# A decoder layer: loads, key blocks and selections in another order at the head, and other buffers for the last tile's experts

## What was changed

At the head, the expert weights are issued by SyncE after the first tile's loads and not by ScalarE; the constant of `sparsify` has a semaphore of its own and is loaded earlier, and VectorE waits for the other constants behind its first selection; ScalarE writes magnitudes ahead of raw values, and b_q4 later; the eight key blocks are made in parts of 4, 2 and 2 around the first two selections; TensorE turns queries and keys as soon as they are selected, without waiting for the values. At the end, the last tile's experts have an input and a hidden buffer each in the scores' buffer, their up-products alternate between two PSUM banks, all eight inputs are made in a row, and the second pair's products follow the first's at once; the deferred products of rows 0 to 7 come after the last gates' transpose.

```diff
+        wide = flat_S.rearrange("p (j e c n) -> p j e c n", j=2, e=NE, c=NC)
+        def x_in(f, e):
+            return x_in_pair[:, e % 2, :, :] if f < TILES - 1 else wide[:, 0, e, :, :]
+        def hid(f, e):
+            return hid_all[:, e % 2, :, :] if f < TILES - 1 else wide[:, 1, e, :, :]
+        def hid_g(f, e):
+            return hid_all[:, 2 + e % 2, :, :] if f < TILES - 1 else wide[:, 1, e, :, :]
+        def up_ps(f, e):
+            col = 512 if f < TILES - 1 or e // 2 % 2 == 0 else 0
+            return psC[:, col + e % 2 * D:col + (e % 2 + 1) * D]
...
-        gates_z = psC[:, 0:TWICE * FIRST].rearrange("p (e n) -> p e n", e=TWICE)
-        up_z = psC[:, 256:256 + TWICE * NC * FIRST].rearrange("p (e c n) -> p e c n", e=TWICE, c=NC)
+        gates_z = psPU[:, 512:512 + TWICE * FIRST].rearrange("p (e n) -> p e n", e=TWICE)
+        up_z = psPU[:, 768:768 + TWICE * NC * FIRST].rearrange("p (e c n) -> p e c n", e=TWICE, c=NC)
...
 SyncE
             sp.dma_start(w_qkv[:, :, :], a["w_qkv"].rearrange("(c p) n -> p c n", p=P)).then_inc(ld_proj, 16)
+            sp.dma_start(same_head[:, :], a["same_head"]).then_inc(ld_same, 16)
             load_xt(1, 1)
...
+            def load_experts():
+                (the four loads that ScalarE issued: w_1, w_2, b_1, b_2)
             for c in range(TILES):
                 tile_io(*divmod(c, QT), c < TILES - QT)
+                if c == 0:
+                    load_experts()
...
 GpSimd
+            def block_keys(lo, hi):
+                pool.wait_ge(ld_const, val(16 * N_CONST))
+                pool.wait_ge(c_k2t, val(NC))
+                for b, g in (divmod(i, NC) for i in range(lo, hi)):
                     nc.gpsimd.tensor_tensor(
                         k2_bd[:, b, g, :, :],
...
                 wait(pool, a_turn, t - 1)
+                pool.wait_ge(a_raw, val(2 * t + 2))
...
+            block_keys(0, 4)
             selected(0, 0)
+            block_keys(4, 6)
             selected(1, 1)
+            block_keys(6, 8)
...
             def experts_in(f, c, lo, hi):
                 pool.wait_ge(f_bc, val(16 * f + 16))
+                if f == TILES - 1:
+                    pool.wait_ge(prob_ready, 2 * SLOTS * TILES)
                 for e in range(lo, hi):
-                    wait(pool, f_h, NE * f + e - 1)
+                    if f < TILES - 1:
+                        wait(pool, f_h, NE * f + e - 1)
...
             (gated: likewise no wait for f_y in the last tile; gelus: none for f_hg)
...
             def segment(i, c, b, qt):
+                if f == TILES - 1 and 7 <= i < 11:
+                    return {7: [(4.5, lambda: experts_in(f, c, 0, NE)), (4.6, lambda: gated(f, 0))],
+                            8: [(0.7, lambda: gated(f, 2))], 9: [(0.7, lambda: gated(f, 4))],
+                            10: [(0.7, lambda: gated(f, 6))]}[i]
...
 ScalarE
             def proj(t, k):
+                nc.scalar.activation(mag[k][:, :], qkv_ps[k][:, 0:3 * D], ACT.Abs).then_inc(a_raw, 1)
                 nc.scalar.activation(raw[k][:, :], qkv_ps[k][:, 0:3 * D], ACT.Copy).then_inc(a_raw, 1)
-                nc.scalar.activation(mag[k][:, :], qkv_ps[k][:, 0:3 * D], ACT.Abs).then_inc(a_raw, 1)
...
-            act.dma_start(w_1[:, :, :, :], a["w_1"].rearrange("e (c p) n -> p e c n", p=P)).then_inc(ld_exp, 16)
-            act.dma_start(w_2[:, :, :, :], a["w_2"].rearrange("e (c p) n -> p e c n", p=P)).then_inc(ld_exp, 16)
-            act.dma_start(b_1[:, :, :], a["b_1"]).then_inc(ld_exp, 16)
-            act.dma_start(b_2[:, :], a["b_2"]).then_inc(ld_exp, 16)
...
-            act.wait_ge(ld_rest, val(16 * N_REST))
-            nc.scalar.activation(b_q4[:, :], b_q[:, :], ACT.Copy, scale=1.0 / HD ** 0.5).then_inc(init, 1)
             kept(0, 0)
             for t in range(2, QT):
                 proj(t, t % 2)
                 kept(t - 1, (t - 1) % 2)
+            act.wait_ge(ld_rest, val(16 * N_REST))
+            nc.scalar.activation(b_q4[:, :], b_q[:, :], ACT.Copy, scale=1.0 / HD ** 0.5).then_inc(init, 1)
...
+                if f == TILES - 1 and 7 <= i < 11:
+                    return {7: [(6, lambda: gelus(f, 0)), (6.1, lambda: gelus(f, 2))], 8: [(6, lambda: gelus(f, 4))],
+                            9: [(6, lambda: gelus(f, 6))]}.get(i, [])
...
 TensorE
             def turn_qk(t, k):
-                pe.wait_ge(a_sel, val(SPREAD * (t + 1)))
+                pe.wait_ge(a_sel, val(SPREAD * t + 2))
...
             def up(f, lo):
-                wait(pe, f_gelu, 2 * (NE * f + lo))
+                wait(pe, f_gelu, 2 * (NE * f + max(lo - 2, 0) if f == TILES - 1 else NE * f + lo))
...
+                if f == TILES - 1 and 7 <= i:
+                    return {7: [(5.5, lambda: up(f, 0)), (5.6, lambda: up(f, 2))],
+                            8: [(5.5, lambda: up(f, 4)), (5.6, lambda: down(f, 0))],
+                            9: [(5.5, lambda: up(f, 6)), (5.6, lambda: down(f, 2))],
+                            10: [(5.6, lambda: down(f, 4))], 11: [(5.6, lambda: down(f, 6))]}.get(i, [])
...
-                return {5: [(3, down_others)], 7: [(30, turn_z)], 8: [(30, spread_z)], 9: [(30, up_first)], 11: [(30, down_first)]}.get(i, [])
+                return {6: [(30, down_others)], 7: [(30, turn_z)], 8: [(30, spread_z)], 9: [(30, up_first)], 11: [(30, down_first)]}.get(i, [])
...
 VectorE
-            dve.wait_ge(ld_const, val(16 * N_CONST))
+            dve.wait_ge(ld_same, 16)
...
             def sparsify(t, k):
-                dve.wait_ge(a_raw, val(2 * (t + 1)))
+                dve.wait_ge(a_raw, val(2 * t + 1))
...
             sparsify(0, 0)
-            dve.wait_ge(init, 1)
+            dve.wait_ge(ld_const, val(16 * N_CONST))
             dve.wait_ge(cleared, 4)
```

More of the change, by code:

```diff
@@ L211, in build @@
         gate_b = sb("gate_b", [P, NE, P])
-        x_in = sb("x_in", [P, 2, NC, P])
+        x_in_pair = sb("x_in", [P, 2, NC, P])
         hid_all = sb("hid_all", [P, 4, NC, P])
-        hid = [hid_all[:, k, :, :] for k in range(2)]
-        hid_g = [hid_all[:, 2 + k, :, :] for k in range(2)]
         fin = sb("fin", [P, D])
@@ L251, in build @@
         psP = psPU[:, 0:512]
-        gates_z = psC[:, 0:TWICE * FIRST].rearrange("p (e n) -> p e n", e=TWICE)
-        up_z = psC[:, 256:256 + TWICE * NC * FIRST].rearrange("p (e c n) -> p e c n", e=TWICE, c=NC)
+        gates_z = psPU[:, 512:512 + TWICE * FIRST].rearrange("p (e n) -> p e n", e=TWICE)
+        up_z = psPU[:, 768:768 + TWICE * NC * FIRST].rearrange("p (e c n) -> p e c n", e=TWICE, c=NC)
         values_ps = [(psB if b < 2 else psPU[:, 512:1024])[:, b % 2 * D:(b % 2 + 1) * D] for b in range(B)]
         sum_z = psS[0:NE, 0:2]
-        up_ps = [psC[:, 512 + j * D:512 + (j + 1) * D] for j in range(2)]
         psN = psPU[:, 512:1024]
@@ L264, in build @@
         ld_const = sem("ld_const")
+        ld_same = sem("ld_same")
         ld_ctx = sem("ld_ctx")
@@ L403, in _ @@
             sp.dma_start(w_qkv[:, :, :], a["w_qkv"].rearrange("(c p) n -> p c n", p=P)).then_inc(ld_proj, 16)
+            sp.dma_start(same_head[:, :], a["same_head"]).then_inc(ld_same, 16)
             load_xt(1, 1)
-            for dst, src in ((ident, "ident"), (ident_h, "ident_h"), (causal_h, "causal_h"), (same_head, "same_head"),
+            for dst, src in ((ident, "ident"), (ident_h, "ident_h"), (causal_h, "causal_h"),
                              (half, "half"), (eps, "eps"), (reach, "reach"), (lean, "lean"), (low, "low"),
@@ L450, in tile_io @@
                     store(c - 2)
+            def load_experts():
+                sp.dma_start(w_1[:, :, :, :], a["w_1"].rearrange("e (c p) n -> p e c n", p=P)).then_inc(ld_exp, 16)
+                sp.dma_start(w_2[:, :, :, :], a["w_2"].rearrange("e (c p) n -> p e c n", p=P)).then_inc(ld_exp, 16)
+                sp.dma_start(b_1[:, :, :], a["b_1"]).then_inc(ld_exp, 16)
+                sp.dma_start(b_2[:, :], a["b_2"]).then_inc(ld_exp, 16)
             for c in range(TILES):
                 tile_io(*divmod(c, QT), c < TILES - QT)
+                if c == 0:
+                    load_experts()
             spread_gates(TILES - 2)
@@ L461, in _ @@
             sp.wait_ge(out_done, 16 * (TILES + 1))
-        N_CONST, N_CTX, N_REST = 15, 9, 7
+        N_CONST, N_CTX, N_REST = 14, 9, 7
         @block.gpsimd
         def _(pool):
[L469 to L472, removed]
+            def block_keys(lo, hi):
+                pool.wait_ge(ld_const, val(16 * N_CONST))
+                pool.wait_ge(c_k2t, val(NC))
+                for b, g in (divmod(i, NC) for i in range(lo, hi)):
                     nc.gpsimd.tensor_tensor(
@@ L581, in experts_in @@
                 pool.wait_ge(f_bc, val(16 * f + 16))
+                if f == TILES - 1:
+                    pool.wait_ge(prob_ready, 2 * SLOTS * TILES)
                 for e in range(lo, hi):
-                    wait(pool, f_h, NE * f + e - 1)
-                    nc.gpsimd.tensor_tensor(x_in[:, e % 2, :, :], xt[:, :, :],
```

(38 more changed lines are left out.)

## What the kernel has to compute

```python
def _sparsify_last_dim_topk(x, keep_k):          # keeps the keep_k largest of |x|
    _, idx = jax.lax.top_k(jnp.abs(x), keep_k)
    ...
# 1. self-attention: q, k, v keep 2 of a head's 16 features, a row keeps 64 scores
q = _sparsify_last_dim_topk(proj(wq), 2)
k = _sparsify_last_dim_topk(proj(wk), 2)
v = _sparsify_last_dim_topk(proj(wv), 2)
scores = jnp.einsum('bhqd,bhkd->bhqk', q, k) / math.sqrt(HEAD_DIM)   # causal
topk_vals, topk_idx = jax.lax.top_k(scores, 64)
attn = jax.nn.softmax(_scatter_last(full_neg_inf, topk_idx, topk_vals), axis=-1)
...
# 2. cross-attention to 64 context rows: softmax(q k^T / 4) v, biases on all
...
# 3. 8 experts, 2 of them gated for each row
mask = jnp.zeros((n, E)).at[rows, top_i].set(top_p)
mask = mask.at[top_i, jnp.arange(K)[None, :]].add(top_p)   # rows 0..7 only
mask = jnp.minimum(mask, expert_capacity)
xin = mask[:, :, None] * flat[:, None, :]
h = jax.nn.gelu(jnp.einsum('ned,edh->neh', xin, w1) + b1, approximate=False)
out = jnp.einsum('neh,ehd->ned', h, w2) + b2
final = jnp.einsum('ne,ned->nd', mask, out)
```

## Where the time went without the edit

| what | before |
|---|---|
| time, median of 3 runs | 1720.57 us (1713.81 to 1727.65) |
| profiled execution: time, span | 1718.24 us, 1716.5 us |
| DVE busy | 1395.7 us (81%) |
| PE, PEld busy | 1302.0 us (76%), 1020.9 us (59%) |
| ACT busy | 1086.0 us (63%) |
| POOL busy | 864.6 us (50%) |
| mean granted TensorE clock | 0.816 of full speed |
| 0 to 31 us: busy PE, DVE, ACT, POOL | 15.38, 11.95, 5.24, 0.69 us |
| 31 to 84 us: busy PE, DVE, ACT, POOL | 13.74, 37.22, 5.65, 29.74 us |
| 1666 to 1717 us: busy PE, DVE, ACT, POOL | 32.11, 7.59, 7.04, 13.29 us |

### One profiled run, no edit

How to read it: one execution, slowest core, us unless ns; L and a number is a source line. 1 busy time by engine, 2 the same in 40 slices (tenths; PEclk the granted TensorE clock), 3 DMA queues, 4 the chain that set the end, 5 groups by cost and what they waited for, 6 DMA issues and landing times. The chain is left out here.

```text
span 1716.5 us, 25904 instructions
## 1 busy us (share of the span) xinstructions
PE 1302.0 (76%) x6475; PEld 1020.9 (59%) x6475; DVE 1395.7 (81%) x3396; ACT 1086.0 (63%) x3058; POOL 864.6 (50%) x1492
## 2 busy tenths in 40 slices
PE   3377887786788898686688979778587989777586
PEld 2255675565667676465576757555476767555454
DVE  4779899988878999888968899999877687989721
ACT  1176585885768686684477766686485878875221
POOL 2445594543638675542446666454273656443322
PEclk7569898796889898696589988888687999886587
DMA  7000000000000000000000000000000000000000
GB/s 214 0 2 7 16 1 7 13 1 13 14 18 6 23 1 7 13 1 13 13 7 17 7 17 4 17 1 7 13 2 20 1 20 7 13 1 4 13 3 16
DMA packets 21855, 24.63 MB, mean 14 GB/s; under 512 B 3881, under 2 KB 19266, under 8 KB 21698
## 3 DMA queue, kind: packets, MB, share of 16 engines
q1 hardware_dynamic: 13840, 16.45, 3.0%
q10 hardware_dynamic: 7858, 6.46, 1.2%
HBM read 20.73 MB, written 2.17 MB: 13 GB/s over the span
## 5 line engine op out<-in xcount | busy, mean ns | idle before, releaser
L968 PE MATMUL psPU<-w_o,w_q 128*128 128x240 f32 x1024 | 303.4, 444 | 100.4 <-DVE keep L1294 100.2
L536 POOL TENSOR_TENSOR prob<-S_all,keep 128x128 f32<-128x128 f32 (+3 forms) x256 | 249.3, 993 | 252.7 <-DVE keep L1294 239.9
L968 PEld LDWEIGHTS psPU<-w_o,w_q 128*128 128x128 f32 x1024 | 221.9, 232 | 164.1 <-issue 140.5
L949 PE MATMUL psSF<-k_t,q_h 128*128 128x256 f32 (+3 forms) x512 | 233.1, 557 | 64.7 <-POOL q_h L527 38.2
L1280 DVE TENSOR_TENSOR_SCAN count<-mark 128x128 f32<-128x128 bf16 (+3 forms) x256 | 225.2, 921 | 4.4
L760 ACT ACTIVATE over<-S_all,thresh 128x128 bf16<-128x128 f32 (+3 forms) x256 | 141.5, 559 | 111.0 <-POOL thresh L569 93.1
L569 POOL TENSOR_TENSOR thresh<-fetched,turn_to 128x2 f32<-128x2 f32 x96 | 33.5, 349 | 315.5 <-DVE fetched L1365 315.3
L976 PEld LDWEIGHTS psO<-v_s,prob_t 128*128 128x128 f32 x1280 | 180.2, 215 | 14.4 <-issue 6.4
L1035 PE MATMUL psC<-x_in,w 128*128 128x128 f32 x1024 | 152.8, 312 | 36.3 <-POOL x_in L584 36.1
L976 PE MATMUL psO<-v_s,prob_t 128*128 128x17 f32 x1280 | 174.6, 274 | 3.2 <-ACT prob_t L792 3.2
L1035 PEld LDWEIGHTS psC<-x_in,w 128*128 128x128 f32 x1024 | 144.9, 224 | 46.5 <-issue 44.7
(11 more groups left out here) (196 smaller groups left out, 2847.4 us busy)
## 6 DMA issues: line engine op xcount, KB each, us to landing
gate_b<-gate_rows SPq DMA_DIRECT2D x16, 512.0 KB, 3.6
w<-in_w ACTq DMA_DIRECT2D x2, 2048.0 KB
x_rows<-in_x SPq DMA_DIRECT2D x16, 128.0 KB, 2.2
out<-fin SPq DMA_DIRECT2D x16, 128.0 KB
x_n<-in_x_t SPq DMA_DIRECT2D x12, 128.0 KB, 3.6
w_qkv<-in_w_qkv SPq DMA_DIRECT2D x1, 768.0 KB, 6.0
prob_t<-in_x_t SPq DMA_DIRECT2D x4, 128.0 KB, 3.3
gate_b<-in_ctx_t ACTq DMA_DIRECT2D x4, 128.0 KB
```

The costliest lines, as they stand in the source:

```text
L536: nc.gpsimd.tensor_tensor(prob[k][:, 0:W], S[(2 * p + k) % 8][:, 0:W], keep[k][:, 0:W], ALU.mult).then_inc(prob_ready, 1)
L949: nc.tensor.matmul(out, q_h[h % 4][:, :], k_t[:, h // 8, ds(half_of(b) * T, W)], start=True, stop=False)
L968: nc.tensor.matmul(psP[:, 0:WARM], w_q2[:, 0, 0:P], w_o[:, 0, 0:WARM], start=True, stop=True)
```

## Timing with the edit

The edit saved 1.5% of the run time.

| what | before | after |
|---|---|---|
| time, median of 6 runs each | 1721.03 us (1713.81 to 1727.65) | 1695.82 us (1691.85 to 1702.77) |
| ratio, 95% interval | | 0.9851 (0.9823 to 0.988) |
| profiled execution: time, span | 1718.24, 1716.5 us | 1697.54, 1695.7 us |
| mean granted TensorE clock | 0.816 | 0.826 |
| first scores start | 83.44 us | 72.79 us (10.65 earlier) |

The three stretches sum to a change of -10.65 + 1.14 - 11.19 = -20.7 us of the spans' 20.8. The profiled executions are one of each; by the ratio the gain is 20.7 to 30.5 us. The medians differ by 25.2 us, 4.5 more than the profiled pair, and for these no stretch can be named. In the profiled pair head and end share the gain about evenly, and the 1,580 us between them stay as they are.

A forecast was written before the change was run, and what follows sets the result against it. The head was taken as a four-tile VectorE chain with gaps, the experts as chained by two buffers. Head 14 + transposes 3 + experts 7 = 24 us; 1720.6 - 24 = 1696.6, predicted 1697 us, range 1688 to 1708.

The forecast's parts named there:

- the head: Between loads and first scores: VectorE's earlier start and two removed waits, 2 + 5.6 + 6.4 = 14 us gained.
- the transposes: At the end: deferred products no longer precede the last tile's transpose (ready 1666.99, transposed from 1670.22); 3.2 us, summed as 3.
- the experts: Last tile's experts, 28.2 us before: all inputs made at once and two more banks leave 21 us, a gain of 7.
- GpSimd now works beside VectorE for longer: In the head: a cost of 1 to 2 us, which a small gap closing ahead of the third tile may give back.
- The earlier start: In the head: VectorE begins after tile 0's magnitudes instead of at 14.45 us after the last constant, about 2 us earlier.
- the two waits: VectorE's idle times in the head, 5.59 us for ScalarE's b_q4 and 6.41 us for GpSimd's first selection, both removed.
- if the low clock lasts through two pairs: Experts' stretch at the end: TensorE nearly without gaps, low clock through two pairs, 21 us estimated, a gain of 7.
- two more banks: Experts' stretch at the end: with all inputs made at once, these let TensorE work nearly without gaps; part of the 7 us.
- The other side: Tiles between head and end, 1,500 us, stretch 2%: 30 us more cancel 24, about 1727 us; within 1% had chance 0.18.

## Review

### Why the prediction was right, and which terms were mis-sized

The prediction was a gain of 24 us, 1697 us; 1695.82 us was measured, 25.2 us below the kernel before. The main cause is the one foreseen, two stretches at the two ends of a kernel whose middle does not move. In the profiled executions the first scores come 10.65 us earlier, because VectorE no longer idles in the head, and the end is 11.19 us shorter, because TensorE works through the last tile's experts without gaps at the high clock. With the head's part of the change alone the kernel took 1707.95 us, 0.9921 of before, with an end of 53.32 us as before (53.31). That the total came so near is in part luck: its terms missed in both directions, the head by 3.4 and the transposes by 2 us too much, the experts by 3 too little. The profiled executions differ by 20.7 us; the 4.5 us more between the medians lie in no stretch that a trace here shows.

- **The head, forecast 14 us, gave 10.65.** The step "GpSimd now works beside VectorE for longer, which I put at 1 to 2 us" was mis-sized. The removed idle times of 5.59, 6.41 and 1.52 us (for ScalarE's scaled bias, for GpSimd's first selection and ahead of the third tile) are all gone, 13.5 us, but VectorE's 44 instructions of the head were busy 52.72 us and not 47.87: 4.85 us given back. With the start 1.45 us earlier, and 0.6 us less from VectorE's last instruction to the first scores, that makes the 10.65 to 0.1. Only the instructions with two inputs in SBUF grew. Scans of 768 columns take 1.76 us alone and up to 2.73 beside GpSimd's key blocks, selections 0.96 and up to 1.86, while the reductions, with one input, took 0.953 us on average both before and after. Some were slowed before the change too, so that the eight scans together have only 0.9 of the 4.85 us. With the key blocks made by ScalarE instead, VectorE's busy time fell to 46.6 us and the first scores came 5.8 us earlier still, under the same loads: this is the proof that GpSimd's work, and not the loads, slowed it. The Trainium skill, page "SBUF — State Buffer", section "Who interferes with whom", states that a VectorE instruction with two SBUF inputs contends with a GpSimd instruction that reads SBUF, and that one with at most one, outside the modes in which VectorE uses two ports, does not; this trace agrees, by the scan's 1.76 and 2.73 us and the reduction's unchanged 0.953.
- **The earlier start, forecast 2 us, gave 1.45.** VectorE now begins as soon as ScalarE has the first magnitudes, at 13.00 us; the projection before it ended 0.5 us later than in the kernel before.
- **Which wait it was.** ScalarE's hold by the expert weights' issues is the largest part that was taken alone: with these issues put back on ScalarE and all else as changed, ScalarE stood in one issue of 4.47 and one of 6.32 us, the context's keys, which the key blocks are made from, came at 29.93 us and not at 18.55, and the first scores at 77.50 and not at 72.79, 4.7 us. With all key blocks put back ahead of the first selection, 2.0 us were lost. What the other parts of the head's change bring apart, some 4 us, was not run. The prediction added the two waits up, and both did go; but once the keys come 11 us earlier, VectorE's second wait is 2.75 us and not 6.41 even with all blocks first, so less than half of it is left for the split to remove.
- **The transposes, forecast 3 us, gave about 1 of themselves.** The deferred products of rows 0 to 7 were moved from ahead of the last tile's transpose into the time in which its gates are written out and loaded back. The 3.2 us between norm and transpose are gone. But the transpose and the products up to the gates then ran at the low clock (granted 0.50) and took 0.7 us more, and the moved products ran low at first (6.79 us, before 5.98). Behind them stand the sums of the gates: the first up-product waited for these until 1671.03, while its input was made from 1668.86 on, and from the gates' turn (the transpose of the gates on TensorE) to the first up-product 7.91 us passed, before 6.44.
- **The experts, forecast 7 us, gave 10.1.** The step "if the low clock lasts through two pairs, I estimate 21 us for this stretch" was mis-sized, because its condition did not come: the stretch took 18.1 us at a granted clock of 1.00, before 28.2 at 0.74. The prediction saw the products moved under the round trip, but not that TensorE thereby comes out of it at the high of its two levels, 2.4 GHz: in the stretch just ahead of the experts the granted clock was 0.81, before 0.54, where TensorE was busy 0.28 of 6.2 us. With the deferred products back in their old place, and the new buffers kept, the first two pairs of up-products took 5.92 us and not 3.84 and the stretch 20.1 us, near the estimated 21; in all four profiled kernels with the products moved and the new buffers the two pairs took 3.84. With the products moved and the two old buffers, TensorE waited 2.87 us for inputs after a pair of 2.05 us, and the next pair took 3.08 at a granted clock of 0.62. The Trainium skill, page "TensorE: Matmul & The Clock Gate", section "Part 1: The HAM clock gate", states that the clock follows how busy the engine has lately been; these pairs agree. The "two more banks" of the forecast are one more for the up-products.
- **The parts of the end.** A buffer for each expert, the second bank and the new order together are worth 7.5 to 7.7 us, the move of the deferred products 3.5 to 3.8, whichever is there first: with the move alone the end took 49.57 us, with the buffers, bank and order alone 45.58, with neither 53.32, with both 42.12.
- **The other side did not come.** The forecast's strongest counter-case was a middle stretched by 2%, 30 us. It was 1.1 us longer in the profiled run, and 1.9 us shorter with the same head and the old end, so that this is no effect of the change that could be told from a run's own spread.

### What to carry to other kernels

Idle time that a reordering removes from VectorE is not all won when GpSimd work that reads two inputs from SBUF moves beside it: price VectorE's two-input instructions at their time beside GpSimd, read from the same trace (here 1.83 us and not 0.96), and look for an engine that does not slow it, here ScalarE. When two waits lie in a row behind one late input, price them by taking that input early first; the second wait may then be smaller. Independent products that must be done anyway can go into a wait of TensorE just ahead of a dense last stretch, where they leave the clock high for what follows; they must fit into the wait, for what runs over delays the stretch (here the wait became 1.5 us longer).

### What was not expected of the hardware

The key blocks slowed with VectorE and not only VectorE by them: eight took 11.99 us in the kernel before, where VectorE idled in the last 4.7 of them, and 14.99 us when all were made ahead of the first selection beside its busier chain, while ScalarE made all of them in 6.49 us in 16 instructions. And a wait of TensorE of 2.87 us between two pairs of products, with the products of rows 0 to 7 moved and the two old buffers, was followed by a pair of 3.08 us and products of 3.67 us, at granted clocks of 0.62 and about 0.5, where the same took 2.05 and 1.89 without such a wait, at 1.00.
